# Down products of a unit on both sides of its third product: a Mamba2 and MLP kernel on one core

## The chip, the core and the metric

The kernel runs on one core of a Trainium2 chip. TensorE multiplies, VectorE and ScalarE work on its results, GpSimd does small side jobs, and SyncE (SP) starts the transfers. The time is device microseconds of one execution, as the median of several runs.

## The reference, cut to what matters

The input is x with 1024 tokens of 512 features. A Mamba2 block and a gated MLP (inner width 1792) run one after the other, then a layer norm, a second gated MLP (inner width 1376) and a second layer norm:

```
h   = res + mamba2(rmsnorm(x, ln1_w), ...)
mlp = silu(h2 @ gate_w.T) * (h2 @ up_w.T) @ down_w.T          # h2 = rmsnorm(h, ln2_w)
x   = _layernorm(x + (h + mlp))
up, gate = x @ W_up.T, silu(x @ W_gate.T)
x   = _layernorm(x + (gate * up) @ W_down.T)
```

Everything is float32. The kernel splits each operand into a rounded part (hi) and its rest (lo), and does each product as three matmuls, hi x hi, hi x lo and lo x hi.

## The kernel before, in words

The two MLPs take most of the time. Their work is cut into 26 units, each of which handles 256 inner features (2 x 128) for one half of the tokens (512). Units 0 and 1 are done in a plain form; units 2 to 25 are the stretch that the change touches. Four stages follow each other: units 2 to 6 and 7 to 13 (first MLP, first and second half of the tokens), 14 to 19 and 20 to 25 (second MLP). In the code k is a unit's number within its stage. Units 19 and 25 have only 128 inner features (half width), since 1376 is 10.75 times 128.

Gate and up of a unit are computed together in the manner of Strassen's scheme (Winograd's form), with seven products instead of eight. A product is 12 matmuls of 256 columns (6 in a half-width unit). On TensorE a unit is, in the order of the code: product 1, 5, 6, 2, 7, then the down products of the unit before (`down`, four chunks of 128 tokens, each 6 matmuls of 512 columns into an accumulator bank of its own, banks 2 to 5), then products 3 and 4. Each engine has its own written-out order of work and waits on semaphores.

Around the change these steps matter, in the order of their engine's queue:

- ScalarE, unit u: `round_sums(u, 1)`, `silu_second(u - 1)`, `p1_copy(u)`, `g_round(u - 1)`, `u2_copy`, `p5_copy`, `silu_first`, in some units `ln_hi`, then `round_raw` and `round_sums` of the next unit, `down_round(u)` (rounds the down weights into down_hi once the down products of unit u - 1 have been read, semaphore `down_used`), and in some units the second `ln_hi`.
- VectorE, unit u: `gate_first(u - 1)`, `gate_second(u - 1)`, `sums_rest(u, 1)`, `g_rest(u - 1)` (the rest of the gated values, which the down products wait for), four `weight_sums`, `sum_c22(u)` (product 3 waits for it), `raw_rest`, `sums_rest`, `raw_rest` of the next unit, then stage work (joins for k = 0, moments for k = 1, `ln_lo` for k = 2 and 3, token sums for k = 3 and 4), `down_rest(u)` (the rest of the down weights, down_lo), and `sum_c12(u)`, which waits for product 3; product 5 of the next unit waits for sum_c12.
- SP: `load_unit_down(u + 1)` waits for `down_rest(u)`, and the loads of raw weights stand between these in its queue.

In the stages 7 to 13 and 14 to 19, the units with k = 2 and 3 (units 9, 10, 16, 17) also carry the transposes of the layer norm of the stage before (`ln_t`, four 128 x 128 transposes into bank 7, line 551): the first set behind product 2, the second set between the down products and product 3. A set waits for `ln_lo` of the set before it, since all use bank 7.

Of the kernel before, what the change touches and what calls it, by code (L numbers as in the profile page):

```python
# [19 lines left out]
CPH = NCH // NHALF  # L20
# [20 lines left out]
UNITS = 2 * (N_MLP + N_FFN)  # L41
# [7 lines left out]
PLAIN = 2  # L49
# [22 lines left out]
def build(nc, rests, scratch, x, pairs, firsts_w, units, downs, cols, rows, ln2, out):  # L72
    ctx = ExitStack()
    with ctx:
# [143 lines left out]
        def down_of(u):  # L218

            if u == UNITS - 1:  # L220
                return [t[:, 0:WIDTH[u], :] for t in (xt0, t0_hi, t0_lo)]
            return [t[:, 0:WIDTH[u], :] for t in (down_raw, down_hi, down_lo)]
# [318 lines left out]
        def _(pe):  # L541
            def three(dst, w_hi, w_lo, m_hi, m_lo, start, stop, shared=False):

                pe.matmul(dst, w_hi, m_hi, start=start, stop=False, skip_group_check=shared)  # L544
                pe.matmul(dst, w_hi, m_lo, start=False, stop=False, skip_group_check=shared)  # L545
                return pe.matmul(dst, w_lo, m_hi, start=False, stop=stop, skip_group_check=shared)  # L546
# [239 lines left out]
            def raw_hl(u):  # L786
                def of(i, f, k):
                    hi, lo = raw_split(u, i // 2)
                    return hi[:, i % 2, f, k, :], lo[:, i % 2, f, k, :]
                return of  # L790

            def product(u, b, weights, which, m_hi, m_lo, k0, t, first):

                tok = slice(t * QT, (t + 1) * QT)
                for f in range(WIDTH[u]):
                    for k in range(2):
                        w_hi, w_lo = weights(which, f, k)
                        last = three(b[:, f * QT:(f + 1) * QT], w_hi, w_lo, m_hi[:, k0 + k, tok], m_lo[:, k0 + k, tok],
                                     first and f == 0 and k == 0, False, shared=True)
                return last  # L800
# [16 lines left out]
            def product6(u, half):  # L817

                pe.wait_ge(p1_rdy, u - PLAIN + 1)
                product(u, B_2, sum_hl, S2, t_hi[half], t_lo[half], 2, 1, False).then_inc(p6_ps, 1)  # L820
# [9 lines left out]
            def product3(u, half):  # L830
                pe.wait_ge(c22_rdy, u - PLAIN + 1)
                product(u, B_3, sum_hl, S4, act_hi[:, half, :, :], act_lo[:, half, :, :], 2, 1, False).then_inc(p3_ps, 1)

            def product4(u, half):
                pe.wait_ge(raw_lo_s[1], u - PLAIN + 1)
                product(u, B_2, raw_hl(u), A22, t_hi[half], t_lo[half], 2, 0, False).then_inc(p4_ps, 1)

            def down(u, first, end):

                s = STAGE_OF[u]  # L840
                start, stop = u == BASE[s], u == LAST_OF[s]
                if first == 0:
                    pe.wait_ge(dlo, H + STEPS + u - PLAIN + 1)
                    pe.wait_ge(g_lo_s, u - PLAIN + 1)
                for t in range(first, end):
                    tok = slice(t * P, (t + 1) * P)
                    if start:
                        pe.wait_ge(acc_free, CPH * (s - 1) + t + 1)
                    for f in range(WIDTH[u]):
                        last = three(B_ACC[t][:, :], g_hl[u % 2][:, 0, f, tok], g_hl[u % 2][:, 1, f, tok],  # L850
                                     down_of(u)[1][:, f, :], down_of(u)[2][:, f, :], start and f == 0, stop and f == WIDTH[u] - 1)
                    if stop and t < CPH - 1:
                        last.then_inc(acc_ps, 1)
                if end == CPH:
                    last.then_inc(down_used, 1)
# [21 lines left out]
            for u in range(PLAIN, UNITS):  # L877
                s, half = STAGE_OF[u], STAGES[STAGE_OF[u]][2]
                k = u - BASE[s]
                ln = s in (1, 2)  # L880
                if k == 0:
                    if s < 2:
                        pe.wait_ge(h2t_lo, CPH * (s + 1))
                    else:
                        pe.wait_ge(lt_lo, CPH * (s - 1))
                product1(u, half)
                product5(u, half)
                product6(u, half)
                product2(u, half)
                if ln and k in (2, 3):  # L890
                    ln_t(s - 1, 2 * k - 4)
                product7(u, half)
                if u == PLAIN:
                    down_step(STEPS - 1)
                else:
                    down(u - 1, 0, CPH if u < UNITS - 1 else 1)
                if ln and k in (2, 3):
                    ln_t(s - 1, 2 * k - 3)
                product3(u, half)
                product4(u, half)  # L900

            down(UNITS - 2, 1, CPH - 1)
# [442 lines left out]
        def _(dve):  # L1345
            def f32(t):
                return t.bitcast(F32)
# [185 lines left out]
            def down_rest(u):  # L1533

                dve.wait_ge(dhi, H + STEPS + u - PLAIN + 1)
                dve.tensor_tensor(down_of(u)[2], down_of(u)[0], f32(down_of(u)[1]), ALU.subtract)\  # L1536
                    .then_inc(dlo, 1)
# [47 lines left out]
            def sums_rest(u, part):  # L1585

                dve.wait_ge(sum_hi_s[part], u - PLAIN + 1)
                dve.tensor_tensor(pair_lo[:, part, :, :, :].rearrange("p j k f -> p (j k f)"),  # L1588
                                  pair_raw[:, part, :, :, :].rearrange("p j k f -> p (j k f)"),
                                  f32(pair_hi[:, part, :, :, :].rearrange("p j k f -> p (j k f)")),  # L1590
                                  ALU.subtract).then_inc(sum_lo_s[part], 1)
# [22 lines left out]
            def gate_second(u):  # L1614
                dve.wait_ge(silu2_rdy, u - PLAIN + 1)
                dve.wait_ge(c22_rdy, u - PLAIN + 1)
                dve.tensor_tensor(cu[:, 1, cols(u)], cu[:, 1, cols(u)], sg[:, 1, cols(u)], ALU.mult).then_inc(g2_rdy, 1)

            def g_rest(u):
                dve.wait_ge(g_hi_s, u - PLAIN + 1)  # L1620
                w = WIDTH[u]
                dve.tensor_tensor(g_hl[u % 2][:, 1, 0:w, :].rearrange("p f (t q) -> p t f q", t=2),
                                  cu[:, :, 0:w * QT].rearrange("p t (f q) -> p t f q", f=w),
                                  f32(g_hl[u % 2][:, 0, 0:w, :].rearrange("p f (t q) -> p t f q", t=2)),
                                  ALU.subtract).then_inc(g_lo_s, 1)
# [145 lines left out]
            for u in range(PLAIN, UNITS):  # L1771
                s = STAGE_OF[u]
                k, more = u - BASE[s], u + 1 < UNITS
                ln = s in (1, 2)
                if u > PLAIN:
                    gate_first(u - 1)
                    gate_second(u - 1)
                    sums_rest(u, 1)
                    g_rest(u - 1)
                if more:  # L1780
                    weight_sums(u + 1, 0)
                    weight_sums(u + 1, 1)
                if u == PLAIN + 3:
                    rest_t(1, 1)
                sum_c22(u)
                if more:
                    raw_rest(u + 1, 0)
                    sums_rest(u + 1, 0)
                    raw_rest(u + 1, 1)
                if s and k == 0:  # L1790
                    for t in range(CPH):
                        join(s - 1, t)
                if s and k == 1:
                    for i in range(CPH):
                        moments(s - 1, i)
                if u == PLAIN + 1:
                    token_sums(1, 0)
                if u == PLAIN + 2:
                    token_sums(1, 1)
                    rest_t(1, 0)  # L1800
                if ln and k in (2, 3):
                    ln_lo(s - 1, 2 * k - 4)
                if ln and k == 3:
                    token_sums(s + 1, 0)
                if ln and k == 4:
                    token_sums(s + 1, 1)
                    rest_t(s + 1, 0)
                if ln and k == 5:
                    rest_t(s + 1, 1)
                down_rest(u)  # L1810
                sum_c12(u)
                if ln and k in (2, 3):
                    ln_lo(s - 1, 2 * k - 3)
            gate_first(UNITS - 1)
            gate_second(UNITS - 1)
            g_rest(UNITS - 1)
            join(s, 0)
            moments(s, 0)
# [64 lines left out]
```

## Time and profile before

| | |
|---|---|
| Median of 3 runs | 538.19 us (538.02 to 538.41) |
| Profiled execution | 538.01 us |
| Its span, first to last instruction | 536.3 us |
| TensorE (PE) busy | 520.8 us, 97% of the span, 3259 matmuls |
| VectorE (DVE) busy | 445.8 us, 83% |
| ScalarE (ACT) busy | 330.8 us, 62% |
| Granted TensorE clock, mean | 0.996 of full speed |

Busy time of PE counts a matmul with its modelled end, so neighbouring matmuls overlap in it; the distance between starts tells the pace. Idle time in brackets behind a row is that of the engine just before the instruction, with what ended it.

### The profile page before, as it was taken

The numbers are of one execution on the slowest core, as the hardware profiler recorded it, in microseconds if no ns is written. First come the engines' busy times: TensorE is split into PE (matmuls) and PEld (weight loads), VectorE is DVE, ScalarE is ACT, GpSimd is POOL, SyncE is SP. The second block draws the span as 40 slices with busy tenths as digits, with TensorE's granted clock in tenths as the row PEclk, the third lists the DMA queues.
The fourth block names the chain that finished last, engine by engine and source line by source line (L and its number), as shares of the span: only waits on it lengthen the run. The fifth ranks groups of instructions, "written<-read, shape, count | busy, mean of one in ns | idle before, by whom it ended". The sixth has DMA issues, their size and how long they took to land.

```text
span 536.3 us, 8791 instructions
## 1 busy us (share of the span) xinstructions
PE 520.8 (97%) x3259; PEld 457.6 (85%) x3259; DVE 445.8 (83%) x659; ACT 330.8 (62%) x516; POOL 89.3 (17%) x136
## 2 busy tenths in 40 slices
PE   7999999989999999999999999999999999999995
PEld 5886677767789999999999999999999988999983
DVE  4897798796667989879997898788978999988765
ACT  6688757853655646555667656556576665676642
POOL 5404313684300000000050000000500000140003
PEclk9999999999999999999999999999999999999998
DMA  8565532210403333222233322223333224322602
GB/s 265 172 200 167 201 106 92 53 69 22 153 1 114 123 119 119 85 102 60 110 117 119 119 93 96 76 92 119 119 117 107 78 79 152 106 71 100 216 2 78
DMA packets 15370, 58.81 MB, mean 110 GB/s; under 512 B 1984, under 2 KB 2016, under 8 KB 12256
## 3 DMA queue, kind: packets, MB, share of 16 engines
q1 hardware_dynamic: 14256, 56.40, 30.9%
q10 hardware_dynamic: 1072, 1.85, 1.3%
q8 instruction: 26, 0.43, 0.3%
q14 instruction: 16, 0.13, 0.1%
HBM read 53.51 MB, written 4.73 MB: 109 GB/s over the span
## 4 chain that ended last, share of the span: by engine, by line
PE 75%; DVE 12%; issue 5%; ACT 5%; DMA 1%; POOL 0%; ACTq 0%; SPq 0%; DVEq 0%; POOLq 0%
PE bank L544 25%; PE bank L545 24%; PE bank L546 24%; DVE xbc L1389 3%; DVE pair_lo L1354 1%; DMA resid<-in_x 1%; DVE att L1443 1%; PE bank L551 1%; DVE act_lo L1378 1%; DVE y L1459 1%; ACT pair_hi L913 1%; DVE normed L1494 1%; DVE state L1476 1%; ACT L1007 0%; ACT xbc L938 0%
## 5 line engine op out<-in xcount | busy, mean ns | idle before, releaser
L544 PE MATMUL bank<-t_hi,pair_hi 128*128 128x256 f32 x276 | 78.0, 283 | 1.3 <-issue 0.9
L545 PE MATMUL bank<-t_lo,pair_hi 128*128 128x256 f32 x276 | 77.3, 280 | 0.0
L546 PE MATMUL bank<-t_hi,pair_lo 128*128 128x256 f32 x276 | 77.2, 280 | 0.0
L544 PE MATMUL bank<-down_hi,g_hl 128*128 128x512 f32 x196 | 76.8, 392 | 0.1
L545 PE MATMUL bank<-down_lo,g_hl 128*128 128x512 f32 x196 | 76.4, 390 | 0.0
L546 PE MATMUL bank<-down_hi,g_hl 128*128 128x512 f32 x196 | 76.4, 390 | 0.0
L544 PE MATMUL bank<-act_hi,pair_hi 128*128 128x512 f32 (+1 forms) x204 | 72.3, 354 | 1.6 <-ACT zs L967 1.0
L546 PE MATMUL bank<-act_hi,pair_lo 128*128 128x512 f32 (+1 forms) x204 | 69.8, 342 | 0.0
L545 PE MATMUL bank<-act_lo,pair_hi 128*128 128x512 f32 (+1 forms) x204 | 69.6, 341 | 0.0
L1086 ACT ACTIVATE down_hi<-down_raw 128x1024 fp32r<-128x1024 f32 (+1 forms) x23 | 24.0, 1042 | 70.4 <-PE bank L546 70.4
L1588 DVE TENSOR_TENSOR pair_lo<-pair_raw,pair_hi 128x1024 fp32r<-128x1024 f32 x48 | 58.5, 1218 | 0.0
L488 POOL TENSOR_SCALAR rstd<-mv 128x1 f32<-128x1 f32 x12 | 5.3, 446 | 302.6 <-DVE mv L1723 301.8
L1161 ACT ACTIVATE pair_hi<-pair_raw 128x1024 fp32r<-128x1024 f32 x48 | 50.8, 1058 | 7.1 <-PE bank L546 6.6
L544 PEld LDWEIGHTS bank<-t_hi,pair_hi 128*128 128x128 f32 x276 | 51.9, 188 | 2.2 <-issue 1.3
L546 PEld LDWEIGHTS bank<-t_hi,pair_lo 128*128 128x128 f32 x276 | 52.0, 188 | 0.0
L545 PEld LDWEIGHTS bank<-t_lo,pair_hi 128*128 128x128 f32 x276 | 51.9, 188 | 0.0
L544 PE MATMUL bank<-act_hi,raw_hi 128*128 128x256 f32 x184 | 51.4, 279 | 0.0
L546 PE MATMUL bank<-act_hi,raw_lo 128*128 128x256 f32 x184 | 51.2, 278 | 0.0
L545 PE MATMUL bank<-act_lo,raw_hi 128*128 128x256 f32 x184 | 51.2, 278 | 0.0
L1536 DVE TENSOR_TENSOR down_lo<-down_raw,down_hi 128x1024 fp32r<-128x1024 f32 (+1 forms) x23 | 27.5, 1196 | 27.7 <-ACT down_hi L1086 27.7
L544 PEld LDWEIGHTS bank<-act_hi,pair_hi 128*128 128x128 f32 x204 | 38.5, 189 | 9.0 <-issue 4.1
L546 PEld LDWEIGHTS bank<-down_hi,g_hl 128*128 128x128 f32 x196 | 36.8, 188 | 7.9
(199 smaller groups left out, 1316.7 us busy)
## 6 DMA issues: line engine op xcount, KB each, us to landing
raw<-in_units SPq DMA_DIRECT2D x24, 1024.0 KB, 4.8
down_raw<-in_downs SPq DMA_DIRECT2D x22, 512.0 KB, 3.4
pair_raw<-in_pairs SPq DMA_DIRECT2D x14, 512.0 KB, 4.6
pair_rests<-pair_lo SPq DMA_DIRECT2D x5, 512.0 KB, 5.1
pair_lo<-pair_rests SPq DMA_DIRECT2D x5, 512.0 KB, 3.5
resid<-in_x SPq DMA_DIRECT2D x8, 256.0 KB, 6.2
down_raw<-in_firsts_w SPq DMA_DIRECT2D x8, 256.0 KB, 3.5
out<-resid SPq DMA_DIRECT2D x8, 256.0 KB, 2.9
```

The lines of the kernel that those rows point to most:

```text
L544: pe.matmul(dst, w_hi, m_hi, start=start, stop=False, skip_group_check=shared)
L545: pe.matmul(dst, w_hi, m_lo, start=False, stop=False, skip_group_check=shared)
L546: return pe.matmul(dst, w_lo, m_hi, start=False, stop=stop, skip_group_check=shared)
L551: last = pe.transpose(dst[:, k * P:(k + 1) * P], src[:, k * P:(k + 1) * P], ident[:, :])
L913: act.activation(pair_hi[:, c % 2, :, :, :].rearrange("p j k f -> p (j k f)"), pair_raw[:, c % 2, :, :, :].rearrange("p j k f -> p (j k f) ...
L1086: act.activation(down_of(u)[1], down_of(u)[0], ACT.Copy).then_inc(dhi, 1)
L1161: act.activation(pair_hi[:, part, :, :, :].rearrange("p j k f -> p (j k f)"), pair_raw[:, part, :, :, :].rearrange("p j k f -> p (j k f)") ...
L1354: dve.tensor_tensor(pair_lo[:, c % 2, :, :, :].rearrange("p j k f -> p (j k f)"), pair_raw[:, c % 2, :, :, :].rearrange("p j k f -> p (j k ...
L1378: dve.tensor_tensor(act_lo[:, half, :, tok], heads(b), f32(act_hi[:, half, :, tok]), ALU.subtract)\
L1389: dve.scalar_tensor_tensor(out=xbc[:, half, j, :], in0=cin[:, j, k:k + HT], scalar=cw[:, j, k:k + 1], in1=xbc[:, half, j, :], op0=ALU.mult ...
L1536: dve.tensor_tensor(down_of(u)[2], down_of(u)[0], f32(down_of(u)[1]), ALU.subtract)\
L1588: dve.tensor_tensor(pair_lo[:, part, :, :, :].rearrange("p j k f -> p (j k f)"), pair_raw[:, part, :, :, :].rearrange("p j k f -> p (j k f)"),
```

## The change

Three edits. On TensorE the down products of units 3 to 24 are divided: two chunks stand in front of product 3 and two behind it. Unit 25 keeps its first chunk in front and the others at the end. On VectorE `down_rest(u)` leaves its place in front of `sum_c12(u)` and goes into the next unit, between `sums_rest(u + 1, 1)` and `g_rest(u)`; the last one stands between `gate_second` and `g_rest` at the end.

```diff
@@ -893,10 +893,12 @@
                 if u == PLAIN:
                     down_step(STEPS - 1)
                 else:
-                    down(u - 1, 0, CPH if u < UNITS - 1 else 1)
+                    down(u - 1, 0, CPH // 2 if u < UNITS - 1 else 1)
                 if ln and k in (2, 3):
                     ln_t(s - 1, 2 * k - 3)
                 product3(u, half)
+                if PLAIN < u < UNITS - 1:
+                    down(u - 1, CPH // 2, CPH)
                 product4(u, half)
 
             down(UNITS - 2, 1, CPH - 1)
@@ -1776,6 +1778,7 @@
                     gate_first(u - 1)
                     gate_second(u - 1)
                     sums_rest(u, 1)
+                    down_rest(u - 1)
                     g_rest(u - 1)
                 if more:
                     weight_sums(u + 1, 0)
@@ -1807,12 +1810,12 @@
                     rest_t(s + 1, 0)
                 if ln and k == 5:
                     rest_t(s + 1, 1)
-                down_rest(u)
                 sum_c12(u)
                 if ln and k in (2, 3):
                     ln_lo(s - 1, 2 * k - 3)
             gate_first(UNITS - 1)
             gate_second(UNITS - 1)
+            down_rest(UNITS - 1)
             g_rest(UNITS - 1)
             join(s, 0)
             moments(s, 0)
```

TensorE in unit 9, the rows around the second set of transposes (L551 into bank 7; banks 2 to 5 are the accumulators of chunks 0 to 3, bank 6 takes product 3). Before:

```order
L544 MATMUL bank5<-down_hi,g0_hl 128x512
L545 MATMUL bank5<-down_lo,g0_hl 128x512
L546 MATMUL bank5<-down_hi,g0_hl 128x512
L551 MATMUL bank7<-ident,resid 128x128 [waits lt_lo,h2t_lo,act_ln_rdy]
L551 MATMUL bank7<-ident,resid 128x128 x3
L544 MATMUL bank6<-act_hi,pair_hi 128x256 [waits c22_rdy]
L545 MATMUL bank6<-act_lo,pair_hi 128x256
L546 MATMUL bank6<-act_hi,pair_lo 128x256
```

TensorE in unit 9, the same place in the changed kernel, and the rows where product 3 ends:

```order
L544 MATMUL bank3<-down_hi,g0_hl 128x512
L545 MATMUL bank3<-down_lo,g0_hl 128x512
L546 MATMUL bank3<-down_hi,g0_hl 128x512
L551 MATMUL bank7<-ident,resid 128x128 [waits lt_lo,h2t_lo,act_ln_rdy]
L551 MATMUL bank7<-ident,resid 128x128 x3
L544 MATMUL bank6<-act_hi,pair_hi 128x256 [waits c22_rdy]
...
L546 MATMUL bank6<-act_hi,pair_lo 128x256
L544 MATMUL bank4<-down_hi,g0_hl 128x512
```

The transposes and product 3 follow chunk 1 (bank 3) and no longer chunk 3 (bank 5); chunks 2 and 3 (banks 4 and 5) follow product 3. The transposes' waits are the same.

VectorE from the end of unit 18 to g_rest in unit 19 (the last row of each piece; down_lo is down_rest, sg<-bank6 sum_c12, the two cu rows gate_first and gate_second, pair_lo sums_rest). Before:

```order
L1524 TENSOR_TENSOR t1_lo<-xt1,t1_hi 128x8x128 [waits t_hi_rdy]
L1536 TENSOR_TENSOR down_lo<-down_raw,down_hi 128x1024 [waits down_hi_rdy]
L1606 TENSOR_TENSOR sg<-bank6,u2s 128x512 [waits second_gated,u2_copied,product3]
L1612 TENSOR_TENSOR cu<-bank1,sg 128x512 [waits g_lo_rdy,product4,silu1_rdy]
L1617 TENSOR_TENSOR cu<-cu,sg 128x512 [waits c22_rdy,silu2_rdy]
L1588 TENSOR_TENSOR pair_lo<-pair_raw,pair_hi 128x1024 [waits sum_hi_rdy1]
L1622 TENSOR_TENSOR g0_hl<-cu,g0_hl 128x2x2x256 [waits g_hi_rdy]
```

VectorE at the same place in the changed kernel:

```order
L1526 TENSOR_TENSOR t1_lo<-xt1,t1_hi 128x8x128 [waits t_hi_rdy]
L1608 TENSOR_TENSOR sg<-bank6,u2s 128x512 [waits second_gated,u2_copied,product3]
L1614 TENSOR_TENSOR cu<-bank1,sg 128x512 [waits g_lo_rdy,product4,silu1_rdy]
L1619 TENSOR_TENSOR cu<-cu,sg 128x512 [waits c22_rdy,silu2_rdy]
L1590 TENSOR_TENSOR pair_lo<-pair_raw,pair_hi 128x1024 [waits sum_hi_rdy1]
L1538 TENSOR_TENSOR down_lo<-down_raw,down_hi 128x1024 [waits down_hi_rdy]
L1624 TENSOR_TENSOR g0_hl<-cu,g0_hl 128x2x2x256 [waits g_hi_rdy]
```

down_lo moves from in front of sum_c12 to in front of g_rest, four instructions later. All its neighbours keep their order.

## Rows read from the trace of the kernel before

**Rows 1.** Windows, the units' stretch: length, each engine's busy us, clock, DMA.
```profile
181.50:521.90 340.40, 339.00 (x2386) 316.70 (x2385) 293.00 (x389) 208.03 (x283) 23.27 (x48) 1.00 0.31 105
```

**Rows 2.** Waits, all engines: waiting line <- releaser: us, times, longest.
```profile
DVE down_lo L1536 <- ACT down_hi L1086: 27.7, 15, 3.0
```

**Rows 3.** Timeline of TensorE, units 8 and 9: start, duration, operation [idle before].
```profile
271.28 0.28 PE L544 MATMUL bank<-t_hi,raw_hi 128*128 128x256 f32 x1
...
280.04 0.40 PE L544 MATMUL bank<-down_hi,g_hl 128*128 128x512 f32 x1
...
285.51 0.60 PE L551 MATMUL bank<-ident,resid 128*128 128x128 f32 x4
...
287.38 0.28 PE L544 MATMUL bank<-t_hi,a_hi 128*128 128x256 f32 x1
...
291.58 0.28 PE L544 MATMUL bank<-t_hi,pair_hi 128*128 128x256 f32 x1
```

**Rows 4.** Timeline of VectorE, unit 9.
```profile
273.83 0.69 DVE L1617 TENSOR_TENSOR cu<-cu,sg 128x512 f32<-128x512 f32 x1
...
275.89 1.22 DVE L1622 TENSOR_TENSOR g_hl<-cu,g_hl 128x1024 fp32r<-128x1024 f32 x1 [0.23 <-ACT g_hl L1135]
277.03 0.68 DVE L1577 TENSOR_TENSOR pair_raw<-raw 128x512 f32<-128x512 f32 x1
...
280.31 0.69 DVE L1600 TENSOR_TENSOR cu<-bank,cu 128x512 f32<-128x512 f32 x1 [0.66 <-PE bank L546]
...
283.85 0.68 DVE L1738 TENSOR_TENSOR act_lo<-bank,act_hi 128x512 fp32r<-128x512 f32 x1
```

**Rows 5.** DMA issues: transfers, KB each, median us to landing.
```profile
down_raw<-in_downs SPq DMA_DIRECT2D x22, 512.0 KB, 3.4
```

**Rows 6.** Timeline of ScalarE, end of unit 9.
```profile
285.79 1.06 ACT L1086 ACTIVATE down_hi<-down_raw 128x1024 fp32r<-128x1024 f32 x1 [1.27 <-PE bank L546]
286.75 0.58 ACT L1041 ACTIVATE xt<-bank 128x512 f32<-128x512 f32 x1
...
287.71 1.06 ACT L1161 ACTIVATE pair_hi<-pair_raw 128x1024 fp32r<-128x1024 f32 x1
288.74 0.63 ACT L1124 ACTIVATE sg<-sg 128x512 f32<-128x512 f32 x1
290.41 0.58 ACT L1095 ACTIVATE bank<-bank 128x512 f32<-128x512 f32 x1 [1.04 <-PE bank L546]
```

**Rows 7.** Timeline, TensorE and VectorE, unit 16.
```profile
389.00 0.39 PE L544 MATMUL bank<-down_hi,g_hl 128*128 128x512 f32 x1
...
389.27 0.69 DVE L1600 TENSOR_TENSOR cu<-bank,cu 128x512 f32<-128x512 f32 x1 [0.86 <-PE bank L546]
...
392.77 0.68 DVE L1738 TENSOR_TENSOR act_lo<-bank,act_hi 128x512 fp32r<-128x512 f32 x1
```

**Rows 8.** Timeline, VectorE and TensorE, unit 19.
```profile
432.43 1.23 DVE L1622 TENSOR_TENSOR g_hl<-cu,g_hl 128x1024 fp32r<-128x1024 f32 x1
...
433.80 0.47 PE L544 MATMUL bank<-down_hi,g_hl 128*128 128x512 f32 x1
```

**Rows 9.** Timeline of TensorE, first matmul of product 5 in unit 21.
```profile
455.85 0.36 PE L544 MATMUL bank<-t_hi,pair_hi 128*128 128x256 f32 x1 [0.89 <-issue]
```

**Rows 10.** Timeline of TensorE: start, longest gap ahead of the units, end.
```profile
1.61 3.25 PE L720 MATMUL bank<-ident 128*128 128x128 f32 x14 [1.61 <-POOL ident L399]
...
6.62 0.66 PE L551 MATMUL bank<-ident,normed 128*128 128x128 f32 x4
...
120.66 0.55 PE L551 MATMUL bank<-ident,normed 128*128 128x128 f32 x3 [1.37 <-DVE normed L1494]
...
529.31 0.39 PE L546 MATMUL bank<-t_hi,g_hl 128*128 128x512 f32 x1
```

**Rows 11.** Windows around that gap and behind the last matmul.
```profile
119.00:122.00 3.00, 1.63 (x13) 1.34 (x13) 3.00 (x8) 1.00 (x3) 0.69 (x1) 1.00 0.25 87
...
532.00:533.00 1.00, 0.00 (x0) 0.00 (x0) 0.54 (x3) 0.70 (x1) 0.31 (x1) 0.50 0.66 248
```

## The prediction

> **What bounds the kernel now.** I read the windows first. From 181.5 to 521.9 us, where the units run, TensorE is busy 339.0 of 340.4 us at a granted clock of 1.00 [rows 1]. So the end is set by TensorE, which is simply full there, and no reordering can win more than the 1.4 us that are idle. The waits come next: VectorE stands 27.7 us in 15 waits for the rounded down weights, ScalarE's tile down_hi [rows 2]. That is idle time of an engine off the path, and taking it away pays only if TensorE waits for that engine somewhere. The timelines say where TensorE comes near to waiting: around the layer-norm transposes (units 9, 10, 16, 17), around the half-width units (19, 25), and after unit 20. Those places I work out one by one; all other units I test once, for the new order's tightest wait.
>
> **A unit in the new order.** I count from the first down matmul. Before, the 24 down matmuls of unit 8 start at 280.04 and the next thing in line stands at 285.51 [rows 3]: 5.47 us, so two chunks are 2.74 us. Product 3 now starts 2.74 us after the down products begin, not 5.47. It needs sum_c22 of VectorE (row of cu, 280.31, only 0.27 us after TensorE has begun the down products and 0.66 us idle before it [rows 4]). The down rest that is put in front of g_rest delays VectorE; the arithmetic below makes it 0.65 us at sum_c22, which then ends at 280.31 + 0.65 + 0.69 = 281.65, against product 3 at 282.78. There are 1.1 us to spare, so an ordinary unit loses nothing. It gains nothing either, since TensorE did not wait there. The DMA of the next down weights is issued behind the down rest and moves with it. By the times worked out below the rest ends some 6 us after the start t of product 4, the transfer takes 3.4 us from issue to landing [rows 5], and it is needed by down_round in the next unit's product 4, 16.1 us after t (271.28 to 287.38 [rows 3]): over 6 us to spare, and what it lacked beyond them would be paid in full in each unit. Behind it in SP's queue stands the next raw load, which in any case waits for a later instruction of VectorE.
>
> **ScalarE.** Down_round waits for the last down matmul, so it now starts at the start of product 4 plus 0.28 us (before: 285.51 to 285.79, the same lag behind the last chunk [rows 3, 6]). Behind it in ScalarE's queue stand round_sums and silu_second, and in two units of each layer-norm stage ln_hi's two copies as well. With those copies silu_second starts 2.95 us after down_round (285.79 to 288.74); without them 1.99, as they hold the queue from 286.75 to 287.71 [rows 6]. So, without them, silu_second ends at t + 0.28 + 1.99 + 0.63 = t + 2.90, and gate_second of VectorE can start at t + 2.95. Before it started at 273.83, product 4 having begun at 271.28, which is t + 2.55 [rows 3, 4]. VectorE's chain begins 0.40 us later.
>
> **The second transposes: the main term.** Two units of each of the two layer-norm stages have a second set of transposes between the down products and product 3. They wait for ln_lo, since both sets use one bank, and ln_lo stands behind sum_c22, two rests and a third in VectorE's queue. In unit 9 ln_lo ran from 283.85 for 0.68 us, to 284.53 [rows 4]; the transposes stood behind four chunks, at 285.51, and did not wait [rows 3]. Behind two chunks they are due at 282.78. Already with VectorE unchanged they would wait 1.8 us. VectorE is later as well: 0.40 from silu_second, plus 1.14 for the down rest (start to start of g_rest and what follows it, 275.89 to 277.03, an instruction of the same size [rows 4]), less the idle time that this swallows, 0.23 before g_rest and 0.66 before sum_c22: 0.65 us. So the wait of unit 9 is 284.53 + 0.65 - 282.78 = 2.4 us, bounded by 1.8 (VectorE not later) and 3.3 (nothing swallowed: 1.54 later).
>
> Unit 10 is worse. In unit 9 ln_hi's second half stands behind the late down_round, so gate_second comes at t + 0.28 + 2.95 + 0.63 + 0.05 = t + 3.9 and not t + 2.95. That is 0.95 more on VectorE, while TensorE itself is 0.3 late by the next term: 2.4 + 0.95 - 0.3 = 3.0 us. In the other layer-norm stage ln_lo ends at 392.77 + 0.68 = 393.45 against down products from 389.00: 4.45 behind their start, where unit 9 has 4.49, but 0.86 us were idle before sum_c22 and are swallowed too [rows 7], so both waits are about 0.25 shorter: 2.15 and 2.75. The four waits are 10.3 us.
>
> The next term is product 6 of the units after these four. It waits for p1_copy, which stands behind silu_second: t + 3.86 plus 0.58 for the copy [rows 6] plus 0.05 for the signal is t + 4.5. Product 6 stood at 291.58, with product 4 at 287.38, at t + 4.2 [rows 3]. Four times 0.3 makes 1.2 us (bounds 0 and 2).
>
> **The half-width units.** Unit 19 has products of half length, so TensorE reaches the down products while VectorE is still at g_rest: g_rest ran from 432.43 for 1.23 us, to 433.66, and the down products started at 433.80, directly behind it [rows 8]. Here nothing hides the down rest: its 1.14 us stand in full in front of g_rest. The 0.40 of silu_second come on top, and g_rest may have waited a little before, which I put at 0.1. I take 1.4 us. Unit 25 has the same shape and loses 1.4 as well. Together 2.8 (bounds 1.1 and 3.2). At the very end the down rest of unit 25 moves in front of its g_rest too, but there it runs beside ScalarE's rounding of g and costs nothing; bare it would be 0.7.
>
> **What is gained.** The first product 5 behind unit 20 comes 0.89 us late [rows 9]. The view names no releaser, only issue; by the code it waits for sum_c12, which stands behind four joins and the down rest on VectorE. The down rest no longer stands there, and product 3 is earlier, so this wait goes. The other half microsecond of idle time [rows 1] lies mostly in the half-width units and stays.
>
> **Sum.** 10.3 + 1.2 + 2.8 - 0.9 = 13.4 us on the profiled execution: its 538.01 us are the span of 536.3 and 1.7 around it, and become 551.4. The median of the runs shown is 0.2 higher, so I forecast 551.5.
>
> **The clock.** All this holds at the full clock. The trace has one fall: the last matmul starts at 529.31, TensorE then does nothing, and between 532 and 533 the granted clock is 0.50 [rows 10, 11]. A gap of 1.37 us before 120.66 left it at 1.00 [rows 10, 11]. My four waits, 2.2 to 3.0 us, lie between those two. The price of a fall is read at the start of the kernel: 14 transposes take 3.25 us from 1.61 on, while four at 6.62 take 0.66 with the pipeline's drain in it [rows 10]; about 5 us pass at half rate, which loses 2.5 us. [...]
>
> **Rivals.**
> 1. The clock falls in some of the four waits. For it: the fall at the end. Against it: the 1.37 us gap and the denser work around my waits. With two falls 551.5 + 5 = 556.5, with four 561.5.
> 2. Product 3 waits for sum_c22 in ordinary units too. It decides when VectorE is over 1.1 us later than worked out. At 0.5 us beyond, some 18 units pay 9 us: 560. Against it: VectorE idles 0.66 us before sum_c22 [rows 4] and catches up behind the rounding.
> 3. The second transposes do not wait, because VectorE, without its 27.7 us of waits [rows 2], reaches ln_lo sooner; then only the half-width units pay, 538.2 + 2.8 - 0.9 = 540.1.
> 4. The other side: VectorE gets so far ahead that the down rest costs nothing in the half-width units either, and 0.9 to 1.4 us of idle time go: 537.0, faster. The point from which it decides is g_rest of unit 19 ending by 433.66 in spite of 1.14 us more in front of it. Against 3 and 4: the freed waits lie at the end of a unit, and the chain to ln_lo begins with sum_c22, which waits for TensorE's product 7, and the chain to g_rest with silu_second, which gets later.
>
> **How the numbers follow.** The forecast has 0.68, with a range of its own of 549 to 554; rival 1 has 0.18, rival 2 0.06, rival 3 0.05, rival 4 0.03. The range that should hold 8 in 10 is 548 to 557: the forecast's own, with its lower bounds, and one or two falls of the clock. About 0.2% (1.1 us) is what a measurement of this kernel can tell from no change. Faster has rival 4's 0.03; within 0.2% 0.02, from the edge of rivals 3 and 4; slower 0.95.
>
> **What would show it.** In the profile after: four waits of the transposes' line for ln_lo, 2 to 3 us each, and none before; the down_lo waits of VectorE for down_hi gone; down products of units 19 and 25 starting 1.4 us later behind g_rest; the 0.89 us after unit 20 gone; product 3 of an ordinary unit directly behind the second chunk. It would be wrong if the transposes followed the second chunk at once, if the granted clock showed falls inside the units, or if product 3 waited all along.

## The result, and the profile after

The changed kernel takes 554.6 us (median of four executions, 553.61 to 555.22), against 538.11 us for the kernel before in the same session: ratio 1.0306 [1.0285, 1.0327], 16.5 us slower. The forecast was 551.5 with a range of 548 to 557. Two of the four executions had a mean granted clock of 0.992 (554.15 and 553.61 us), two of 0.988 (555.05 and 555.22); the profile is of the first, whose own time is 554.15 us and whose span is 552.4.

The waits of TensorE in the units. The first two lines have no counterpart in the trace of before; the other two stood there with 0.2 us each. Columns: waiting line, releaser, total us, times, longest.

```profile
PE bank L551 <- DVE act_lo L1740: 9.6, 4, 2.8
PE bank L544 <- DVE g_hl L1624: 2.1, 2, 1.1
PE bank L544 <- ACT u2s L1104: 0.6, 2, 0.3
PE bank L544 <- ACT bank L1097: 0.2, 1, 0.2
```

The first line is the second set of layer-norm transposes (L551) waiting for ln_lo: four times, 9.6 us. The second is the down products of the two half-width units, waiting for g_rest. Together they are 11.7 of the 16.5 us. The 27.7 us that VectorE stood for down_hi [rows 2] are gone from its waits. They bought nothing measurable: the run with the rest moved alone, below, is without them too and takes 538.44 us.

Unit 9 in the timeline of TensorE after (start, duration, operation, idle before); it answers to [rows 3].

```profile
280.25 0.40 PE L544 MATMUL bank<-down_hi,g_hl 128*128 128x512 f32 x1
...
282.76 0.39 PE L546 MATMUL bank<-down_hi,g_hl 128*128 128x512 f32 x1
285.25 0.63 PE L551 MATMUL bank<-ident,resid 128*128 128x128 f32 x4 [2.10 <-DVE act_lo L1740]
285.64 0.36 PE L544 MATMUL bank<-act_hi,pair_hi 128*128 128x256 f32 x1
...
287.15 0.40 PE L544 MATMUL bank<-down_hi,g_hl 128*128 128x512 f32 x1
...
289.90 0.28 PE L544 MATMUL bank<-t_hi,a_hi 128*128 128x256 f32 x1
```

The last matmul of the second chunk starts at 282.76 and the next thing was due 0.23 later, at 282.99. The transposes come at 285.25, so TensorE loses 2.26 us (the 2.10 in brackets leaves out the drain of the matmul before it). Before, at four chunks, the transposes stood at 285.51 and found ln_lo done [rows 3, 4]. So the change moved their place 2.7 us nearer to the front, but what they wait for did not move with them.

VectorE in the same stretch of after, answering to [rows 4].

```profile
274.31 0.69 DVE L1619 TENSOR_TENSOR cu<-cu,sg 128x512 f32<-128x512 f32 x1 [0.46 <-ACT sg L1126]
274.92 1.22 DVE L1590 TENSOR_TENSOR pair_lo<-pair_raw,pair_hi 128x1024 fp32r<-128x1024 f32 x1
276.06 1.22 DVE L1538 TENSOR_TENSOR down_lo<-down_raw,down_hi 128x1024 fp32r<-128x1024 f32 x1
277.19 1.22 DVE L1624 TENSOR_TENSOR g_hl<-cu,g_hl 128x1024 fp32r<-128x1024 f32 x1
...
280.86 0.69 DVE L1602 TENSOR_TENSOR cu<-bank,cu 128x512 f32<-128x512 f32 x1
...
284.42 0.68 DVE L1740 TENSOR_TENSOR act_lo<-bank,act_hi 128x512 fp32r<-128x512 f32 x1
```

The down rest (down_lo) costs 1.13 us in front of g_rest, and the idle 0.23 before g_rest and 0.66 before sum_c22 are swallowed: those brackets of [rows 4] are empty now. Before, ln_lo began 3.81 us behind the first down matmul (283.85 less 280.04), now 4.17.

The granted clock around the wait of unit 10, and in unit 17, in windows of after (stretch: length, busy us of PE, PEld, DVE, ACT and POOL, clock, DMA).

```profile
301.00:304.00 3.00, 0.85 (x4) 0.38 (x2) 3.00 (x4) 1.38 (x2) 0.00 (x0) 1.00 0.00 0
304.10:307.40 3.30, 2.74 (x13) 2.78 (x14) 1.93 (x5) 0.00 (x0) 0.00 (x0) 0.50 0.65 196
307.50:310.50 3.00, 3.00 (x16) 2.54 (x16) 0.69 (x1) 0.00 (x0) 0.00 (x0) 1.00 0.33 134
...
420.20:423.50 3.30, 2.72 (x13) 2.75 (x14) 1.95 (x5) 0.00 (x0) 0.00 (x0) 0.50 0.75 218
```

And what TensorE does there in unit 10.

```profile
304.66 1.08 PE L551 MATMUL bank<-ident,resid 128*128 128x128 f32 x4 [2.81 <-DVE act_lo L1740]
305.39 0.56 PE L544 MATMUL bank<-act_hi,pair_hi 128*128 128x256 f32 x1
...
307.83 0.39 PE L544 MATMUL bank<-down_hi,g_hl 128*128 128x512 f32 x1
```

In about the last half microsecond of the wait the clock drops to its lower level (0.50 is 1.2 GHz) and stays there while work is back. The transposes take 0.73 us from start to start, where unit 9 shows 0.39, and product 3 takes 2.44 against 1.51: 1.27 us lost on top of the wait. In the kernel before, the clock was 1.00 through all the units [rows 1]. This is the part of the loss that the forecast left out.

### The profile page after: what moved, and what is told of

Read it like the earlier page. It is cut to its first block, busy times and chain, and to the rows that moved or that the text cites. A ratio compares the mean times of both kernels' runs of the same rounds, so it can differ in the third digit from the quotient of the medians.

```text
span 552.4 us, 8791 instructions
## 1 busy us (share of the span) xinstructions
PE 525.9 (95%) x3259; PEld 459.7 (83%) x3259; DVE 444.3 (80%) x659; ACT 327.6 (59%) x516; POOL 86.3 (16%) x136
## 4 chain that ended last, share of the span: by engine, by line
PE 66%; DVE 16%; ACT 7%; issue 7%; DMA 1%; SPq 1%; POOL 0%; ACTq 0%; POOLq 0%; DVEq 0%
PE bank L544 22%; PE bank L545 21%; PE bank L546 21%; DVE xbc L1391 3%; DVE pair_lo L1590 2%; DMA pair_raw<-in_pairs 1%; DVE g_hl L1624 1%; DVE raw_lo L1560 1%; ACT pair_hi L1163 1%; DVE pair_lo L1356 1%; PE bank L551 1%; DVE att L1445 1%; DVE cu L1619 1%; DVE normed L1496 1%; DVE y L1461 1%
## 5 line engine op out<-in xcount | busy, mean ns | idle before, releaser
L544 PE MATMUL bank<-act_hi,pair_hi 128*128 128x512 f32 (+1 forms) x204 | 73.7, 361 | 2.1 <-ACT zs L969 1.5
L488 POOL TENSOR_SCALAR rstd<-mv 128x1 f32<-128x1 f32 x12 | 4.0, 334 | 319.4 <-DVE mv L1725 318.6
L545 PEld LDWEIGHTS bank<-act_lo,pair_hi 128*128 128x128 f32 x204 | 39.4, 193 | 5.6 <-issue 0.9
```

## Experiments

Three theories were told apart. A: the forecast's own terms, with falls of the clock on top. B: the down rest's new place makes VectorE late in every unit. C: dividing the down products costs TensorE something by itself.

The ledger that follows serves all of them. For each unit it takes the start of product 4 (the matmuls of t_hi with raw_hi, or a_hi in some units) in the kernel's profile less that in the kernel before, with the difference of unit 2 set to nothing, so it shows where time is lost or won, in us, as a running total. The units left out carry small drifts. After product 3 of a unit the total holds what that unit has lost.

| product 4 of unit | after | transposes last | division alone | rest moved alone | one rest moved | all waits filled |
|---|---|---|---|---|---|---|
| 8 | -0.25 | -0.24 | 2.83 | -0.32 | -0.31 | -0.27 |
| 9 | 2.08 | -0.28 | 5.48 | -0.32 | -0.31 | 2.06 |
| 10 | 6.66 | -0.25 | 8.46 | -0.32 | -0.32 | 5.36 |
| 11 | 6.98 | -0.13 | 9.53 | -0.32 | -0.31 | 5.67 |
| 15 | 7.11 | 0.00 | 11.89 | -0.32 | -0.31 | 5.79 |
| 16 | 9.27 | -0.04 | 14.37 | -0.32 | -0.31 | 7.96 |
| 17 | 13.63 | -0.07 | 17.26 | -0.32 | -0.32 | 11.07 |
| 18 | 13.85 | 0.03 | 18.25 | -0.32 | -0.32 | 11.31 |
| 19 | 15.28 | 1.46 | 19.72 | 0.45 | -0.29 | 12.72 |
| 20 | 15.21 | 1.39 | 19.69 | 0.45 | -0.30 | 12.64 |
| 21 | 14.12 | 0.29 | 19.69 | -0.70 | -1.43 | 11.55 |
| 24 | 14.26 | 0.43 | 21.45 | -0.70 | -0.96 | 11.69 |
| 25 | 15.65 | 1.83 | 22.88 | 0.13 | -0.94 | 13.10 |

**The transposes behind the last chunk.** The division stays; the second set of transposes goes to its old distance, behind all four chunks and in front of product 4.

```diff
                 else:
                     down(u - 1, 0, CPH // 2 if u < UNITS - 1 else 1)
-                if ln and k in (2, 3):
-                    ln_t(s - 1, 2 * k - 3)
                 product3(u, half)
                 if PLAIN < u < UNITS - 1:
                     down(u - 1, CPH // 2, CPH)
+                if ln and k in (2, 3):
+                    ln_t(s - 1, 2 * k - 3)
                 product4(u, half)
```

> The changed kernel, with the second layer-norm transposes moved behind the third and fourth chunk, so that they stand between these and product 4. Theory A (the loss is the transposes' wait for ln_lo, 10.2 us, with the two falls of the clock that it brings, some 2.6 us, and product 6's waits of 1.0 us behind it): all three go, and what stays is the two half-width units, 2.7 us, less 1.2 gained: 539.7 us. Theory B (the down rest in front of g_rest makes VectorE late everywhere, and that is the loss): little changes, 550 us or more. Theory C (dividing the down products costs TensorE itself, some 0.7 us in each of 22 units): 554 us, with no wait in the rows that would explain it.

Measured: 540.06 us, ratio 1.0035 [1.0022, 1.0048]. The timeline of TensorE in unit 9 of this kernel:

```profile
286.77 0.39 PE L546 MATMUL bank<-down_hi,g_hl 128*128 128x512 f32 x1
287.00 0.60 PE L551 MATMUL bank<-ident,resid 128*128 128x128 f32 x4
```

The transposes follow the down products 0.23 us behind, with no wait, and from 181.5 to 525 us the granted clock is 1.00. One moved line takes away 14.5 of the 16.5 us: the four waits, the falls of the clock behind them, and the late product 6 that followed from them. The division itself is still there, so theory C falls: at product 4 of units 8 to 18 the ledger stays within 0.3 of the kernel before. What is left of the loss is the half-width units, 1.43 at unit 19 and 1.40 at unit 25, less the gain of 1.10 at unit 21.

**The division alone.** The down rest is put back where it was, ahead of sum_c12.

```diff
                     sums_rest(u, 1)
-                    down_rest(u - 1)
                     g_rest(u - 1)
...
                     rest_t(s + 1, 1)
+                down_rest(u)
                 sum_c12(u)
...
-            down_rest(UNITS - 1)
             g_rest(UNITS - 1)
```

> The down products divided as in the changed kernel, the down rest left at its old place in front of sum_c12. Theory A: the rest now waits for a down_round that comes only after the fourth chunk, sum_c12 stands behind it, and product 5 waits some 0.45 us in each of about 20 ordinary units, 9 us; the second transposes still wait, about 2 us each, 8 us; the half-width units wait for a late gate_second, 1.4 us each. In all about 559 us. Theory B: VectorE is not late any more, 541 us. Theory C: 554 us.

Measured: 561.33 us, ratio 1.0432 [1.0411, 1.0454], slower than the whole change. First its waits of TensorE, then the start of product 5 of unit 3 on TensorE, and VectorE just before it.

```profile
PE bank L544 <- issue: 8.2, 21, 1.0
PE bank L551 <- DVE act_lo L1740: 6.9, 4, 1.7
```

```profile
195.35 1.23 DVE L1538 TENSOR_TENSOR down_lo<-down_raw,down_hi 128x1024 fp32r<-128x1024 f32 x1 [2.77 <-ACT down_hi L1088]
196.49 0.68 DVE L1608 TENSOR_TENSOR sg<-bank,u2s 128x512 f32<-128x512 f32 x1
...
197.28 0.36 PE L544 MATMUL bank<-t_hi,pair_hi 128*128 128x256 f32 x1 [0.31 <-issue]
```

The down products now end later, so ScalarE rounds the next down weights later, VectorE's down_lo waits 2.77 us for them, sum_c12 (L1608) stands behind it and ends at 197.17, and product 5 starts 0.11 after that. This happens 21 times; an ordinary unit gets 0.5 to 0.7 us longer by the ledger. The view names no releaser, only issue; the order of these rows tells it. So the two halves of the change belong together: the division needs the down rest out of the way, and theory A's 559 was short by two microseconds here. The four transposes still wait, 6.9 us in all.

**The rest moved alone.** Down products undivided, the down rest in its new place.

```diff
-                    down(u - 1, 0, CPH // 2 if u < UNITS - 1 else 1)
+                    down(u - 1, 0, CPH if u < UNITS - 1 else 1)
...
                 product3(u, half)
-                if PLAIN < u < UNITS - 1:
-                    down(u - 1, CPH // 2, CPH)
```

> The down rest moved into the next unit as in the changed kernel, the down products undivided in front of product 3 as before. Theory A: the transposes do not wait, the clock stays at 0.996; only the half-width units pay, about 0.9 us each, and 1.2 us are gained at unit 21 and at the start: 538.7 us. Theory B: most of the loss, 550 us or more. Theory C: 538 us, so that this run and the division alone tell A from C only by the waits in the rows.

Measured: 538.44 us, ratio 0.9999 [0.999, 1.0009]: no difference that can be measured. Theory B falls: units 9 to 18 stand at -0.32 throughout. The rest's new place costs in the half-width units alone (0.77 and 0.83 by the ledger) and wins 1.15 at unit 21. The wait of the half-width unit 19, in this kernel:

```profile
434.24 0.47 PE L544 MATMUL bank<-down_hi,g_hl 128*128 128x512 f32 x1 [1.04 <-DVE g_hl L1622]
```

**A fill for two of the waits.** In units 10 and 17, ahead of the second transposes, TensorE gets 24 transposes of the identity into bank 0, which is free there; their results are not used.

```diff
                     down(u - 1, 0, CPH // 2 if u < UNITS - 1 else 1)
+                if ln and k == 3:
+                    pe.wait_ge(silu1_rdy, u - PLAIN + 1)
+                    for _ in range(24):
+                        pe.transpose(B_1[:, 0:P], ident[:, :], ident[:, :])
                 if ln and k in (2, 3):
                     ln_t(s - 1, 2 * k - 3)
```

> The changed kernel, with 24 transposes of the identity into bank 0, which is free there, ahead of the second transposes in units 10 and 17 alone; their results are not used. If the clock falls because TensorE stands idle in these two waits, the granted clock goes back to 0.996, the waits shrink from 2.7 to under 1 us, and 2.6 us come back: 552.0 us. If the falls have another cause, or cost nothing, 554.6 us. The wait itself ends when VectorE is ready, so filling it gives nothing by itself.

Measured: 552.73 us, ratio 1.0265 [1.025, 1.0281]. The fill in unit 10, then unit 16, which has none, with its windows:

```profile
300.63 2.78 PE L900 MATMUL bank<-ident 128*128 128x128 f32 x24
303.49 0.63 PE L551 MATMUL bank<-ident,resid 128*128 128x128 f32 x4
...
398.93 0.63 PE L551 MATMUL bank<-ident,resid 128*128 128x128 f32 x4 [1.93 <-DVE act_lo L1744]
```

```profile
396.00:399.70 3.70, 1.77 (x12) 1.29 (x11) 2.79 (x4) 2.75 (x5) 0.00 (x0) 1.00 0.14 18
399.80:403.10 3.30, 3.30 (x14) 3.01 (x14) 0.69 (x1) 0.00 (x0) 0.00 (x0) 0.50 0.75 295
403.20:406.00 2.80, 2.80 (x17) 2.42 (x17) 0.00 (x0) 0.60 (x1) 0.00 (x0) 1.00 0.00 0
```

The falls of units 10 and 17 are gone, as expected if they come from TensorE standing idle. But one fall appears in unit 16, some 0.8 us after work has come back from a wait of 1.93 us. In the profile of after, unit 16 had a wait of 1.96 and no fall. That fits the median, 0.7 above the expectation: the other three executions have mean clocks of 0.993 and 0.994 like the profiled one, but no trace. And one cannot say from the length of a wait alone whether the clock falls with it. Here the whole stretch at the lower level has work in it, and unit 16 costs 1.6 us more than without the fall (the running total rises there by 3.71, in after by 2.16), not 1.3.

**All four waits filled.** The same with 16 transposes in units 9 and 16 and 24 in units 10 and 17.

```diff
                 if ln and k in (2, 3):
+                    pe.wait_ge(silu1_rdy, u - PLAIN + 1)
+                    for _ in range((16, 24)[k - 2]):
+                        pe.transpose(B_1[:, 0:P], ident[:, :], ident[:, :])
+                if ln and k in (2, 3):
                     ln_t(s - 1, 2 * k - 3)
```

> The changed kernel with unused transposes of the identity in all four waits of the second transposes, 16 in units 9 and 16 and 24 in units 10 and 17. If the clock falls only because TensorE stands idle in these waits, no fall is left inside the units, and the time is 551.4 us, the changed kernel less two to three falls of 1.3 us; the wait for ln_lo itself stays, as it ends when VectorE is ready. If falls remain although the waits are filled, 552.7 us or more.

Measured: 551.58 us, ratio 1.0238 [1.0224, 1.0252]. The windows of this kernel, all units and the two places of the falls above:

```profile
181.50:548.10 366.60, 358.03 (x2505) 331.75 (x2504) 299.62 (x409) 208.33 (x289) 25.34 (x56) 1.00 0.29 100
301.00:304.00 3.00, 3.00 (x26) 2.83 (x25) 3.00 (x4) 1.37 (x2) 0.00 (x0) 1.00 0.00 0
399.80:403.10 3.30, 3.12 (x22) 2.87 (x22) 0.82 (x2) 0.10 (x1) 0.00 (x0) 1.00 0.78 268
```

```profile
304.65 0.63 PE L551 MATMUL bank<-ident,resid 128*128 128x128 f32 x4 [0.18 <-DVE act_lo L1744]
305.03 0.36 PE L544 MATMUL bank<-act_hi,pair_hi 128*128 128x256 f32 x1
```

The transposes of unit 10 start at 304.65, where after has 304.66: the fill does not shorten the wait, it only keeps TensorE at work in it. No clock falls, the transposes take 0.38 us instead of 0.73, and the kernel is 3.0 us faster than after by the medians, which come from two sessions. In the ledger, whose two kernels are both profiled executions, it is 15.65 less 13.10, 2.55 us for the two falls, 1.27 each. That splits the loss: 2.5 to 3 us the clock, the rest the waits and what follows them.

**All mended.** The transposes last, and units 18 and 24, those in front of a half-width unit, are as they were before: the down products that run in them undivided, and their down rest at its old place. The half-width unit 19 itself keeps its down products divided.

```diff
+WHOLE = [u - 1 for u, w in enumerate(WIDTH) if w == 1]
...
-                    down(u - 1, 0, CPH // 2 if u < UNITS - 1 else 1)
-                if ln and k in (2, 3):
-                    ln_t(s - 1, 2 * k - 3)
+                    down(u - 1, 0, 1 if u == UNITS - 1 else CPH if u in WHOLE else CPH // 2)
                 product3(u, half)
-                if PLAIN < u < UNITS - 1:
+                if PLAIN < u < UNITS - 1 and u not in WHOLE:
                     down(u - 1, CPH // 2, CPH)
+                if ln and k in (2, 3):
+                    ln_t(s - 1, 2 * k - 3)
...
-                    down_rest(u - 1)
+                    if u - 1 not in WHOLE:
+                        down_rest(u - 1)
                     g_rest(u - 1)
...
+                if u in WHOLE:
+                    down_rest(u)
                 sum_c12(u)
```

> The changed kernel with the second transposes behind the fourth chunk, and with units 18 and 24, those in front of a half-width unit, as they were before (down products undivided, down rest in front of sum_c12). Theory A: the 2.7 us of the half-width units go as well, and only the gain of 1.2 us is left, so about 537.2 us, 0.2% faster than before. If the half-width units paid for something else than the down rest in front of g_rest, it stays near 540.

Measured: 538.16 us, ratio 0.9994 [0.9985, 1.0004], a microsecond above the expectation and no different from before. VectorE and TensorE at unit 19 of this kernel:

```profile
428.45 1.22 DVE L1539 TENSOR_TENSOR down_lo<-down_raw,down_hi 128x1024 fp32r<-128x1024 f32 x1
429.59 0.68 DVE L1609 TENSOR_TENSOR sg<-bank,u2s 128x512 f32<-128x512 f32 x1
...
430.37 0.36 PE L545 MATMUL bank<-t_hi,pair_hi 128*128 128x256 f32 x1 [0.39 <-issue]
```

The gain at unit 21 is there, but the half-width unit 19 now has the wait of the second experiment: the down rest stands in front of sum_c12, which ends at 430.27, and product 5 waits. It loses 0.86 us there (the ledger of this kernel goes from -0.02 to 0.84), which eats most of the gain. In unit 18 VectorE now has two down rests, that of unit 17 from 417.38 and its own from 428.45; before, the rest of unit 17 lay in unit 17, and unit 19 did not wait for sum_c12. So in front of unit 19 either place costs something once the units around it are changed. Unit 25 did not pay: the ledger of this kernel stands at -0.22 at unit 24 and at -0.21 at unit 25, where after lost 1.39.

**One rest moved.** The kernel before, with the down rest moved in units 2 and 20 alone, the two behind which product 5 comes late.

```diff
+LATE = [PLAIN, BASE[3]]
...
+                    if u - 1 in LATE:
+                        down_rest(u - 1)
                     g_rest(u - 1)
...
-                down_rest(u)
+                if u not in LATE:
+                    down_rest(u)
                 sum_c12(u)
```

> The kernel before with one edit: the down rests of units 2 and 20 alone move into the next unit, in front of g_rest; all others and all down products stay. Theory A: this takes the whole gain there is, the late product 5 after unit 20 (0.9 to 1.05 us) and the small one after unit 2 (0.2), so about 537.0 us; the moved rests cost nothing, as units 3 and 21 are of full width. If the gain at unit 21 came from the earlier product 3 and not from the moved rest, 538.2.

Measured: 537.51 us, ratio 0.9981 [0.9971, 0.999], against 538.57 for before in the same batch; the only version faster than both kernels, by 1 us, and half a microsecond above the expectation. Product 5 of unit 21 and of unit 22 on TensorE:

```profile
454.03 0.28 PE L545 MATMUL bank<-t_hi,pair_hi 128*128 128x256 f32 x1
...
469.66 0.36 PE L545 MATMUL bank<-t_hi,pair_hi 128*128 128x256 f32 x1 [0.23 <-issue]
```

The 0.89 us in front of product 5 in unit 21 [rows 9] are gone (the ledger wins 1.13 there), and 0.47 come back one unit later, where the down rest is again in front of sum_c12 and TensorE has arrived earlier. Product 3 stands here behind all four chunks, as before, so the gain at unit 21 comes from the moved rest.

## Where the prediction was right and where it was wrong

The forecast of 551.5 was 3.1 us short; 554.6 lies above its own 549 to 554 and within the 548 to 557 that allowed for falls of the clock. Its terms beside what the trace of after shows:

| term of the sum | forecast, us | measured, us |
|---|---|---|
| second transposes, units 9, 10, 16, 17 | 2.4, 3.0, 2.15, 2.75 | 2.26, 2.98, 2.12, 2.86 |
| product 6 behind them, four times | 1.2 | 1.0 |
| half-width units 19 and 25 | 2.8 | 2.7 |
| product 5 behind unit 20 | -0.9 | -1.05 |
| falls of the clock | 0 | 2.5, in two units |

**The step that failed is the clock.** The prediction took the full clock through all four waits and gave falls in some of them, its rival 1, a chance of 0.18. Two of the four waits had one, those of 2.8 and 2.7 us in the brackets of units 10 and 17; units 9 and 16 (2.1 and 1.96) had none. So it was rival 1 that came about, with two falls in the profiled execution. The executions at a mean clock of 0.988 are 1.3 us longer than those at 0.992 (the mean of 555.05 and 555.22 less that of 554.15 and 553.61); a third fall in them would fit, but they have no trace. The Trainium skill's page "TensorE: Matmul & The Clock Gate", section "HAM oscillation — how this bites in real kernels", tells of a matmul kernel whose waits for transfers, longer than the four here, left the work behind every one of them to start at the low clock. Here two of four shorter waits did so, and where the fill gave TensorE work in all four it kept its clock.

**The price of a fall was too high**, 2.5 us by the start of the kernel [rows 10], where 1.27 and 1.6 were measured. The slow pace at the start was no recorded fall either: the windows of before read a granted clock of 1.00 there, from 0 to 8 us. In units 10 and 17 the clock fell some 0.6 us before the wait ended, so a part of the low stretch lies where TensorE has nothing to do. With the measured price, rival 1's two falls would have read 554.0 instead of 556.5.

**The transposes** came out within 0.2 us each, by two errors of opposite sign in unit 9. VectorE was 0.36 us later and not 0.65: gate_second stands 2.84 us behind product 4 at 271.47, not 2.95, and the idle time swallowed was 1.06 us from start to start, not the 0.89 of the brackets. And the transposes started 0.15 us after ln_lo's end (284.42 + 0.68 = 285.10, against 285.25), which the sum left out. That the total for unit 9 came so close is in part luck. Rival 3, that they would not wait, fell: the 27.7 us of VectorE's waits [rows 2] were not in the chain to ln_lo.

**Ordinary units** neither lost nor won, as forecast. The margin of product 3 was put at 1.1 us. Unit 12, in the trace of after:

```profile
335.53 0.68 DVE L1602 TENSOR_TENSOR cu<-bank,cu 128x512 f32<-128x512 f32 x1
...
337.02 0.39 PE L546 MATMUL bank<-down_hi,g_hl 128*128 128x512 f32 x1
337.25 0.28 PE L544 MATMUL bank<-act_hi,pair_hi 128*128 128x256 f32 x1
```

sum_c22 ends at 336.21 and product 3 follows the second chunk directly, at 337.25: 1.04 to spare. So rival 2 fell. But one margin does not hold for all units: in unit 11, behind the layer norm, 0.34 are left (320.94 + 0.68 against 321.96). In unit 5, where rest_t stands ahead of sum_c22, product 3 waits 0.1 us.

**The half-width units** lost 1.33 and 1.37 us, with 1.05 and 1.06 as idle in the brackets, the first of them here, with VectorE's row ahead of it; it answers to [rows 8].

```profile
448.05 1.22 DVE L1624 TENSOR_TENSOR g_hl<-cu,g_hl 128x1024 fp32r<-128x1024 f32 x1
...
449.42 0.47 PE L544 MATMUL bank<-down_hi,g_hl 128*128 128x512 f32 x1 [1.05 <-DVE g_hl L1624]
```

The down rest ran from 446.92 right in front of that g_rest, as the prediction had it, and rival 4 fell with this.

**The gain** was 1.05 instead of 0.9, because the 0.89 of the bracket leaves out the drain and the restart around a wait: from the product ahead of it to product 5 unit 21 took 2.47 us before (453.38 to 455.85) and 1.42 after (469.04 to 470.46). A second, smaller gain of the same kind in unit 3 (0.3) had not been counted.

From the first to the last product 4 the ledger has 15.65 us, and the profiled executions differ by 16.1 (554.15 less 538.01). The half microsecond between lies ahead of that stretch: product 4 of unit 2 starts at 178.61 before and at 179.05 after. From product 4 of unit 25 to the end of the span both take 14.4 us, so the last down rest, moved in front of its g_rest, cost nothing, as forecast.

## What to carry to other kernels

When a block of work on the engine that bounds is divided around another step, look at what else sits at the seam: here a set of transposes lost the 2.7 us that had covered their wait, and moving that one line gave back 14.5 of 16.5 us. VectorE's large wait total off the path, 27.7 us, was no reserve here; the reserve was the idle time of TensorE in front of a step that waited for VectorE, 0.9 us. And a new wait on TensorE has a second price where the clock falls with it, 1.3 to 1.6 us each in these runs, so a margin for it belongs in the forecast.

## What was not expected of the hardware

The length of a wait did not tell whether the clock fell. After: falls in units 10 and 17, none in 16 behind 1.96 us. With units 10 and 17 filled: a fall in unit 16 behind 1.93 us, setting in some 0.8 us after work was back, and none in unit 9 behind 2.10. In the division alone, four waits of 1.7 us left it at 1.00. What decides between them was not found. Transposes of the identity, whose results go nowhere, were work enough to hold the clock at 1.00 through all four waits, and were worth 2.5 us in the ledger and 3.0 by the medians.
